# Recommender tower on one core: reordering transposes, products and layers within a step, and picking three tables of step 0 whole

### What does this kernel compute?

```python
e = jnp.stack([tbl_f[ids[:, f]] for f in range(27)], axis=1)     # 2048 x 27 x 128
x = jnp.einsum('bfd,bgd->bfg', e, e)[:, i > j]                   # 351 products a sample
h = jnp.concatenate([bottom, x, bottom], axis=1)                 # 2048 x 607
h = jnp.maximum(h @ W_top1 + b_top1, 0.0)                        # 512
h = jnp.maximum(h @ W_top2 + b_top2, 0.0)                        # 256
y = h @ W_top3                                                   # 1
```

### Which lines change?

The order inside a step is written out anew: transposes come in pairs among the picks, the first transposes of the second tile stand ahead of the first tile's products, layer 2 stands between the last transposes and the second tile's products, and in step 0 the second tile's transposes are woven into the first tile's products. In step 0 the tables 7, 8 and 9 are picked from the staged float32 table in one float32 matmul a chunk; their low halves are made after all one-hots of the step. The stage buffers are dealt out differently (`STAGE`), the one-hot ring has 13 chunks, `y_sb` lies in `hid2`, and the last layer's weights `ones` are 128 columns wide.

```diff
--- before.py
+++ after.py
@@ -46,10 +46,13 @@
 PASSES = [(0, 0), (1, 0), (0, 1)]
 
 STAGES = 6
+STAGE = [0, 1, 2, 3, 4, 5, 0, 3, 4, 5]
+
+WHOLE = range(7, NP)
 PIDS_RING = 4
 
 FIRST_PIDS = range(PIDS_RING, NP)
-ONEHOT_RING = 10
+ONEHOT_RING = 13
 
 QUADS = 4
 GROUPS = 128 // QUADS
@@ -74,7 +77,6 @@
 UNIT_TILES = TILES
 UNIT = UNIT_TILES * 128
 UNITS = BATCH // UNIT
-KEPT = 2
 
 TURN_WIDTH = 4
 TURNS = -(-NG // TURN_WIDTH)
@@ -111,14 +113,17 @@
 
 
     t = TILES * s
-    picks = [("pick", s, n) for n in range(NP)]
+    p = [("pick", s, n) for n in range(NP)]
+    a, b = turns(t), turns(t + 1)
     if s == 0:
-        return picks[:2] + woven(picks[2:], turns(t), 1) + prods_of(t) + turns(t + 1) + prods_of(t + 1)
-    out = woven(picks, turns(t), 2) + prods_of(t)
-    mlp, y = layers(s - 1), [("y", s - 1, 0)]
+        return (p[:4] + a[:2] + p[4:6] + a[2:4] + p[6:9] + a[4:] + p[9:] + woven(prods_of(t), b, 1)
+                + prods_of(t + 1))
+    h, y = layers(s - 1), [("y", s - 1, 0)]
+    out = p[:3] + a[:2] + p[3:6] + a[2:4] + p[6:8] + a[4:] + p[8:] + b[:1] + prods_of(t)
     if s < STEPS - 1:
-        return out + mlp[:1] + woven(mlp[1:], turns(t + 1), 1) + prods_of(t + 1)[:2] + y + prods_of(t + 1)[2:]
-    out += mlp[:KEPT] + turns(t + 1) + prods_of(t + 1) + mlp[KEPT:] + [("last", 0, 0)] + y
+        return (out + h[:1] + b[1:2] + h[1:2] + b[2:3] + h[2:4] + b[3:] + h[4:] + prods_of(t + 1)[:2] + y
+                + prods_of(t + 1)[2:])
+    out += h[:1] + b[1:] + h[1:2] + prods_of(t + 1) + h[2:4] + [("last", 0, 0)] + h[4:] + y
     return out + [("last", c, 0) for c in range(1, KC1)] + layers(s)[NC1:] + [("y", s, 0)]
 
 
@@ -172,9 +177,9 @@
         hid1 = sb("hid1", [128, NC1, UNIT], fp32)
         hid2 = sb("hid2", [128, NC2, UNIT], fp32)
         weighted = hid2[:, 0, :]
+        y_sb = hid2[0:1, 1, :]
         first_pids = [(x1[:, n, :] if n < KC1 else hid2[:, n - KC1, :]).bitcast(i32) for n in range(len(FIRST_PIDS))]
-        ones = sb("ones", [128, 1], fp32)
-        y_sb = sb("y_sb", [1, UNIT], fp32)
+        ones = sb("ones", [128, 128], fp32)
         ident = sb("ident", [128, 128], fp32)
         row_id_i = sb("row_id_i", [128, PICK_CHUNKS], i32)
         row_id = sb("row_id", [128, PICK_CHUNKS], fp32)
@@ -308,16 +313,16 @@
             def load_table(n):
                 rows_of = tables[PICKED[n]].rearrange("(p c) d -> p c d", p=PICK_PART)
                 for p0, p1 in PARTS:
-                    sp.dma_start(staged[n % STAGES][p0:p1, :, :], rows_of[p0:p1, :, :]
-                                 ).then_inc(table_loaded[n % STAGES], 16)
+                    sp.dma_start(staged[STAGE[n]][p0:p1, :, :], rows_of[p0:p1, :, :]
+                                 ).then_inc(table_loaded[STAGE[n]], 16)
 
             sp.dma_start(gids[:, :, :], gather_ids[:, :, :]).then_inc(gids_loaded, 16)
             for n in range(STAGES):
                 load_table(n)
-            for n in range(NP - STAGES):
-
-                sp.wait_ge(low_ready, n + 1)
-                load_table(n + STAGES)
+            for n in range(STAGES, NP):
+
+                sp.wait_ge(low_ready, STAGE[n] + 1)
+                load_table(n)
             sp.dma_start(w1_staged[0], w_bottom[0, :, :]).then_inc(w1_loaded[0], 16)
             sp.dma_start(w1_staged[1], w_bottom[1, :, :]).then_inc(w1_loaded[1], 16)
             for c in range(CHUNKS):
@@ -331,7 +336,7 @@
 
             def store_y(unit):
                 sp.wait_ge(shared_free, PLACE["y", unit, 0] + 1)
-                sp.dma_start(out[unit, :, :], y_sb[:, :]).then_inc(y_stored, 16)
+                sp.dma_start(out[unit, :, :], y_sb).then_inc(y_stored, 16)
 
             for unit in range(UNITS):
                 for t in range(UNIT_TILES):
@@ -378,8 +383,8 @@
                 act.dma_start(b2_sb[:, :], b2[:, :]).then_inc(weights_loaded, 16)
 
             def high_half(n):
-                act.wait_ge(table_loaded[n % STAGES], 16 * len(PARTS) * (n // STAGES + 1))
-                nc.scalar.copy(halves[0:PICK_PART, n, :, 0, :], staged[n % STAGES][0:PICK_PART, :, :]
+                act.wait_ge(table_loaded[STAGE[n]], 16 * len(PARTS) * (n // STAGES + 1))
+                nc.scalar.copy(halves[0:PICK_PART, n, :, 0, :], staged[STAGE[n]][0:PICK_PART, :, :]
                                ).then_inc(high_ready, 1)
 
             def copy_shared(item):
@@ -399,12 +404,13 @@
                     nc.scalar.activation(hid1[:, n, :], bank[:, 0:UNIT], ACT.Relu,
                                          bias=b1_sb[:, n:n + 1]).then_inc(shared_free, 1)
                 elif what == "h2":
+                    if n == 1 and s > 0:
+
+                        act.wait_ge(y_stored, 16 * s)
                     nc.scalar.activation(hid2[:, n, :], bank[:, 0:UNIT], ACT.Relu,
                                          bias=b2_sb[:, n:n + 1]).then_inc(shared_free, 1)
                 else:
-                    if s > 0:
-                        act.wait_ge(y_stored, 16 * s)
-                    nc.scalar.copy(y_sb[0:1, :], bank[0:1, 0:UNIT]).then_inc(shared_free, 1)
+                    nc.scalar.copy(y_sb, bank[0:1, 0:UNIT]).then_inc(shared_free, 1)
 
             def copy_turned(tile, i):
                 q = tile * TURNS + i
@@ -416,8 +422,9 @@
 
             def copy_products(tile, u):
                 q = tile * USES + u
-                if u == 0 and tile == 0:
-                    act.wait_ge(low_ready, NP)
+                if u == 0 and tile < 2:
+
+                    act.wait_ge(low_ready, max(n for n in range(NP) if STAGE[n] // per_buffer == tile) + 1)
                 elif u == 0 and tile >= 2:
                     act.wait_ge(scratch_written, (tile - 1) * (16 * QUADS))
                 act.wait_ge(prods_full, q + 1)
@@ -466,7 +473,7 @@
 
             def low_half(n):
                 dve.wait_ge(high_ready, n + 1)
-                nc.vector.tensor_tensor(halves[0:PICK_PART, n, :, 1, :], staged[n % STAGES][0:PICK_PART, :, :],
+                nc.vector.tensor_tensor(halves[0:PICK_PART, n, :, 1, :], staged[STAGE[n]][0:PICK_PART, :, :],
                                         halves[0:PICK_PART, n, :, 0, :].bitcast(fp32), ALU.subtract
                                         ).then_inc(low_ready, 1)
 
@@ -550,8 +557,10 @@
                     low_half(1)
                     for n in range(1, NP):
                         make_onehots(0, n)
-                        if n + 1 < NP:
+                        if n + 1 not in WHOLE and n + 1 < NP:
                             low_half(n + 1)
+                    for n in WHOLE:
+                        low_half(n)
                     split_w1()
                     continue
                 for n in range(NP):
@@ -579,11 +588,20 @@
 
             def pick(s, n, dst):
                 g = s * NP + n
-                if s == 0:
+                whole = s == 0 and n in WHOLE
+                if whole:
+                    pe.wait_ge(table_loaded[STAGE[n]], 16 * len(PARTS) * (n // STAGES + 1))
+                elif s == 0:
                     pe.wait_ge(low_ready, n + 1)
+                elif s == 1 and n == 0:
+                    pe.wait_ge(low_ready, NP)
                 for c in range(PICK_CHUNKS):
                     pe.wait_ge(onehot_ready, g * PICK_CHUNKS + c + 1)
-                    for half in range(HALVES):
+                    if whole:
+                        last = nc.tensor.matmul(dst, staged[STAGE[n]][0:PICK_PART, c, :],
+                                                onehot[0:PICK_PART, (g * PICK_CHUNKS + c) % ONEHOT_RING, :].bitcast(fp32),
+                                                start=(c == 0), stop=(c == PICK_CHUNKS - 1))
+                    for half in range(0 if whole else HALVES):
                         last = nc.tensor.matmul(dst, halves[0:PICK_PART, n, c, half, :],
                                                 onehot[0:PICK_PART, (g * PICK_CHUNKS + c) % ONEHOT_RING, :],
                                                 start=(half == 0 and c == 0),
@@ -640,7 +658,7 @@
                     last = layer2(s, n, bank[:, 0:UNIT])
                 else:
                     pe.wait_ge(weighted_ready, s + 1)
-                    last = nc.tensor.matmul(bank[0:1, 0:UNIT], ones[:, :], weighted, start=True, stop=True)
+                    last = nc.tensor.matmul(bank[:, 0:UNIT], ones[:, :], weighted, start=True, stop=True)
                 last.then_inc(shared_full, 1)
 
             def transpose_rows(tile, i):
```

### Where does the old version spend its time?

The page is one execution under the profiler, slowest core; times in us unless marked ns, Lnnn a source line. Parts: engine busy times, 40 slices in busy tenths (PEclk is TensorE's granted clock), DMA queues, the critical chain, the costliest instruction groups (busy, mean ns, idle before and its releaser), DMA issues.

```text
span 417.7 us, 8174 instructions
## 1 busy us (share of the span) xinstructions
PE 383.6 (92%) x3104; PEld 359.6 (86%) x3104; DVE 239.7 (57%) x747; ACT 161.1 (39%) x291; POOL 264.3 (63%) x283
## 2 busy tenths in 40 slices
PE   0886889999999999999999999999999999999997
PEld 0865789989899989989799898989899898999885
DVE  3899668940499126980379404991269703892120
ACT  2354253234422444225433354224342253324532
POOL 4777777777777777775776757764776747710020
PEclk9999999999999999999999999999999999999999
DMA  7996475544175343653345342653337432420220
GB/s 189 254 258 165 125 192 137 120 89 123 53 155 112 79 110 88 149 102 93 71 118 125 85 102 53 156 104 72 98 78 147 104 85 70 127 72 2 68 55 0
DMA packets 50331, 45.80 MB, mean 110 GB/s; under 512 B 30443, under 2 KB 42368, under 8 KB 50292
## 3 DMA queue, kind: packets, MB, share of 16 engines
q0 software_dynamic: 8832, 18.09, 18.3%
q1 hardware_dynamic: 28980, 16.17, 15.6%
q10 hardware_dynamic: 12480, 11.02, 11.5%
HBM read 39.27 MB, written 5.98 MB: 108 GB/s over the span
## 4 chain that ended last, share of the span: by engine, by line
PE 84%; DVE 7%; ACT 4%; DMA 2%; issue 1%; SPq 0%
PE shared L587 36%; PE prods L670 25%; PE shared L599 10%; PE shared L621 7%; PE turned L654 5%; DVE onehot L542 4%; DVE halves L469 3%; DMA products<-in_tbl 2%; ACT features L414 2%; PE prods L599 1%; PE shared L643 1%; ACT hid L399 1%; ACT hid L402 1%; ACT features L394 1%; SPq L311 0%
## 5 line engine op out<-in xcount | busy, mean ns | idle before, releaser
L293 POOL DMA_INDIRECT rows<-in_tbl,gids x272 | 260.9, 959 | 105.6 <-issue 78.6
L542 DVE TENSOR_SCALAR onehot<-pids,row_id 125x256 fp32r<-125x256 int32 x592 | 181.4, 383 | 31.6 <-PE shared L587 27.0
L587 PE MATMUL shared<-onehot,halves 125*128 125x256 f32 x1280 | 178.8, 294 | 15.3 <-DVE halves L469 10.8
L587 PEld LDWEIGHTS shared<-onehot,halves 125*128 125x128 f32 x1280 | 163.5, 193 | 23.7 <-issue 11.7
L670 PEld LDWEIGHTS prods<-features 128*108 128x108 f32 x1024 | 99.0, 175 | 16.2 <-ACT features L414 12.7
L670 PE MATMUL prods<-features 128*108 128x108 f32 x1024 | 102.9, 260 | 9.2 <-ACT features L414 8.7
L425 ACT COPY products<-prods 108x864 f32<-108x864 f32 x64 | 56.2, 879 | 63.5 <-PE prods L670 63.4
L394 ACT COPY features<-shared 128x256 f32<-128x256 f32 x80 | 29.8, 373 | 127.0 <-PE shared L587 127.0
L522 DVE TENSOR_SCALAR hid<-hid,w_sb 128x256 f32<-128x256 f32 x8 | 2.8, 353 | 103.2 <-ACT hid L402 103.2
L654 PE MATMUL turned<-ident,rows 128*128 128x128 f32 x272 | 42.5, 273 | 4.6 <-DMA rows<-in_tbl,gids 3.0
L599 PE MATMUL shared<-x_half,w_half 128*128 128x256 f32 (+1 forms) x336 | 45.2, 288 | 0.0
(11 more groups left out here) (26 smaller groups left out, 67.6 us busy)
## 6 DMA issues: line engine op xcount, KB each, us to landing
pids<-in_pick_ids ACTq DMA_DIRECT2D x74, 128.0 KB
scratch<-products SPq DMA_DIRECT2D x62, 91.1 KB
products<-in_tbl SPq DMA_DIRECT2D x10, 448.0 KB
rows<-in_tbl,gids POOLq DMA_INDIRECT x272
x<-scratch SPq DMA_DIRECT2D x47, 52.0 KB
x<-in_bottom_t SPq DMA_DIRECT2D x8, 128.0 KB, 2.3
x<-scratch SPq DMA_DIRECT2D x47, 6.5 KB
hid<-in_w_pairs SPq DMA_DIRECT2D x3, 234.0 KB
```

The source lines that it names most:

```text
L293: pool.indirect_dma_start(rows[:, q % ROW_SLOTS, j * DIM:(j + 1) * DIM], None, tables[f][:, :], bass.IndirectOffsetOnAxis(ap=gids[:, s, t ...
L542: nc.vector.tensor_scalar(onehot[0:PICK_PART, w % ONEHOT_RING, :], ids[0:PICK_PART, :], row_id[0:PICK_PART, c:c + 1], None, ALU.is_equal). ...
L587: last = nc.tensor.matmul(dst, halves[0:PICK_PART, n, c, half, :], onehot[0:PICK_PART, (g * PICK_CHUNKS + c) % ONEHOT_RING, :], start=(hal ...
```

### What were the times without the change?

| | before |
|---|---|
| time, median of 3 runs | 419.53 us (418.69 to 419.8) |
| profiled execution | 419.57 us, span 417.7 us |
| TensorE matmuls busy | 383.6 us (92%) |
| VectorE busy | 239.7 us (57%) |
| ScalarE busy | 161.1 us (39%) |
| GpSimd busy | 264.3 us (63%) |
| granted TensorE clock | full (mean 1.0) |
| chain that ended last | TensorE 84%, VectorE 7%, ScalarE 4%, DMA 2% |

### What happened to the run time?

New time over old: 0.960, so faster.

The changed kernel takes 402.72 us (median of 4 runs, 401.56 to 403.98) against 419.66 us, a ratio of 0.960 (95% interval 0.9565 to 0.9634): 16.9 us less. The profiled execution spans 401.2 us against 417.7 us.

What follows compares the result with a forecast made beforehand. The prediction took TensorE, 92% busy at full granted clock, to bound the kernel. It summed 419.5 - 9 (copy waits) - 4.5 (ring) + 0.5 (step 0) = 406.5 us, range 402 to 412.

Steps and rivals of the forecast that it cites:

- The waits for copies: TensorE's products and layer 2 waiting for ScalarE transpose copies and the last activation: 9 us gained, under 2 us remaining.
- The one-hot ring: Late picks held to VectorE's pace: three more chunks made ahead take 0.94 us from each of seven steps, 4 to 5 us.
- step 7 has little of it: In the last step, the three more chunks made ahead were to gain little of their 0.94 us.
- Step 0: First step: picks about even, then a shorter lead for step 1; 0.5 us lost in the sum.
- the picks about even: In step 0, three low halves of 1.26 us leave the path; three picks go from 2.65 to 3.4 to 3.7 us.
- the later split of the layer-1 weights: Low halves delay this split in step 0 by 2 to 4 us; step 1's shorter lead loses 0.5 to 1 us.
- The strongest way to the other side: Step 0 grows some 8 us, step 1 starves, removed waits return as one-hot waits: about 422 us; slower given 0.04.

### Why was the prediction right?

The time of 402.72 us lies in the range (402 to 412 us), 0.7 us from its lower end; 406.5 us was forecast, 13 us of gain where 16.9 us came. The gains came by the mechanisms that were named, but order and ring were both sized too small, and a term that the sum lacked (1.7 us, the widened weights below) brought the time to the edge; that it stayed in the range is luck. The main cause is the one that was named first: TensorE, which sets the pace, no longer stops for ScalarE's copies, because other matmuls now stand between a copy's source and its first reader. With the old order put back in steps 1 to 7 alone, the kernel took 414.1 us, so the order is worth 11.4 us (11.0 us in these steps by the traces). In the changed kernel the products wait once for a transpose copy instead of 15 times (1.1 us instead of 8.7 us), and layer 2 no longer waits for its activations (2.0 us before).

**The waits for copies, sized at 9 us: right in kind, too small.** A middle step gained 1.66 us from the order, where its three recorded stops were 0.63, 0.22 and 0.61 us, together 1.46 us. From the 10.7 us of recorded waits I had taken off nearly 2 us for stops that would remain, but part of what remained was in step 0 (1.1 us) and not in these steps. Part of the difference stands in the rows: the products behind a stop took 3.29 and 6.33 us and without one 3.20 and 6.30 us, so a stop also slows the matmul after it. Most of the gain was in a single move: with the old order and only the first transpose group of the second tile moved ahead of the first tile's products (which also leaves a layer-2 product between the last transposes and the second tile's products), a middle step fell from 47.67 to 46.40 us, against 46.01 us with the whole new order. Something was given back at the end: in step 7 the last layer for the samples of step 6 now waits 1.18 us for VectorE, so step 7 and the tail gained 1.06 us from the order and not more.

**The one-hot ring, sized at 4 to 5 us: right, a little small.** With the ring back at ten chunks the kernel took 408.08 us, 5.4 us more. VectorE makes a chunk in 0.313 us and TensorE uses eight in about 2.0 us, while VectorE needs 2.5 us for them, so late picks run at VectorE's pace; three more chunks made ahead shorten that. The expectation that step 7 has little of it failed: with ten chunks and the new order, step 7 and the tail took 0.9 us longer, and VectorE needed 21.09 us for 70 chunks there, although the kernel before, with ten chunks, had spent 20.20 us on them. What goes with it in the traces is GpSimd: during these 70 chunks it was busy with gathers for 12.29 us, in step 7 of the kernel before for 8.68 us, and in a middle step, where 70 chunks took 21.92 us, for 16.62 us. In these rows the chunks are slower the more gathers run beside them; no run took the gathers away, so it is not shown to be the cause.

**Step 0, sized at 0.5 us lost (the picks about even, 0.5 to 1 us for the later split of the layer-1 weights): right in sign, with the wrong reason.** In the profiled execution it lost 1.3 us, and its first products began 2.25 us later (49.66 against 47.41 us). Most of that, some 1.6 us, was the clock, for which the prediction had no term: after a gather wait of 2.58 us TensorE was granted 0.50 of its clock (1.2 GHz) from about 35.9 to 39.2 us, and one pick from halves that fell partly into this stretch took 3.02 us and two whole float32 picks 7.83 us. The same step 0 at full clock, in the profiled execution of the kernel with the last layer's weights one column wide, took 2.16 and 7.07 us for them and began its products at 47.84 us, 0.43 us later than before. So "about even" nearly held for the picks. Weaving the second tile's transposes into the products won 0.9 us (15.32 us from the first products to step 1, 16.23 us before); in the execution at full clock a further gather wait of 1.19 us took that back, and step 0 lost 0.6 us. The delayed split of the layer-1 weights cost nothing: the 13 chunks for step 1 were ready at 63.97 us, a microsecond before step 1 began. Without the whole picks the first products began at 47.59 us, and the time fell by only 0.7 us, inside the scatter, so a cost of the whole picks is not shown. Whether the change makes a fall of the clock more likely is not shown either.

**The widened weights of the last layer: missed.** The prediction gave them no term. With one column again the changed kernel took 405.1 us, 2.4 us more; the trace accounts for 0.26 us in each of six middle steps and 0.1 us after them, about 1.7 us, and executions with the same granted clock differ by 1.7 to 2.0 us. In the kernel before, 128 columns alone saved 1.2 us (0.6 to 1.7 us). Behind the one-column weights the next weight load started 0.44 us after the load before it; behind 128 columns it started 0.03 us after it. But 0.09 of the 0.25 us a step come already ahead of the last layer's matmul, so the late load is not the whole of it. The Trainium skill, page "TensorE: Matmul & The Clock Gate", section "Architectural detail: the array is 16× 32×32, not 1× 128×128", says that the queue can pull weight loads ahead of running matmuls, and the trace agrees: the next products' weights began to load at 107.90 us, while the last layer's matmul ran from 107.67 to 108.28 us. The Trainium skill, page "TensorEngine Tiling (Array Packing)", section "Key Properties", says: "Changing tiling mode (not just tile) drains the TensorE". The late load fits that, but no row here shows which mode an instruction ran in, so it is not shown to be the reason.

The terms, from the traces: order 11.0 us (six steps of 1.66 us and 1.06 us), ring 5.3 us (six of 0.73 us and 0.9 us), wide weights 1.7 us, step 0 a loss of 1.3 us (at the clock that it had); together 16.7 us, against a span shorter by 16.5 us. So the effects add.

The strongest way to the other side, that the removed waits come back as waits for one-hots, did not come: with the ring at ten chunks and the new order the kernel was still 10.8 us faster than before (408.08 against 418.89 us in the same comparison).

### What carries over to other kernels?

Where one engine sets the pace (TensorE was 92% busy here) and stops briefly at the same place in every step, look for independent work of that engine, from the other half of the step, that is about as long as the awaited copy, and put it just there; one well-placed move brought 1.27 of 1.66 us a step here. Once the stops are gone, the engine that feeds it (here the one-hots) can pace it, so try a deeper ring in the same change; here it was worth 5.4 us. Before a few microseconds in one stretch are put down to the code, compare the granted clock of that stretch in both traces. Look also at the matmuls with very narrow weights between wide ones: compare the start of the next weight load with the matmul before it.

### What did the runs show of the hardware?

A float32 matmul with one column of weights cost the stretch around it 0.25 us more than the same matmul with 128 columns (6.71 against 6.46 us), although its own weight load is shorter (0.09 against 0.30 us for two): the next weight load began 0.44 us after it and not 0.03 us. A stop of TensorE costs a little more than its recorded idle time: the sixteen groups of products ahead of the last layer (128 columns wide in both) took 3.04 us without a stop (150.69 to 153.73 us) and 3.12 us behind a stop of 0.61 us (106.83 to 109.95 us with the old order). Two whole float32 picks took 7.07 us at full granted clock, against 4.08 us for two picks from float32r halves; they took 7.83 us where the clock was 0.50 for the first 1.5 us or so of them. Around the end of a gather wait of 2.2 to 2.6 us in step 0, four profiled executions (of the changed kernel and of three variants of it) show TensorE at 0.50 of its clock (1.2 GHz) for a few microseconds, 0.72 on the mean from 34 to 40 us; the kernel before had a wait of 2.17 us there and kept the full clock. VectorE's 70 one-hot chunks took 21.92 us with 16.62 us of GpSimd's gathers beside them, 21.09 us with 12.29 us and 20.20 us with 8.68 us.
